# DVE's large two-operand operations in pieces of 512 columns, in a fused pair of graph layers

## The edit

Each of these DVE operations is issued as 4 pieces (2 for 1024 columns) of 512 columns; only the last piece raises the semaphore. In sweep 0 each piece leaves its own maximum in a new tile `m_p`, and `item_bounds` first reduces `m_p` to `m_t`.

```diff
+PIECE = 512
+        m_p = sb("m_p", [P, 2, N // PIECE], fp32)
 # item_value, sweep 1
-                    V.tensor_tensor(val[jj][:, 0:HALF], off[:, HALF:N], s1_all[:, HALF:N], ALU.add
-                                    ).then_inc(S["val_ready"], 1)
+                    for p in range(0, HALF, PIECE):
+                        ins = V.tensor_tensor(val[jj][:, p:p + PIECE], off[:, HALF + p:HALF + p + PIECE],
+                                              s1_all[:, HALF + p:HALF + p + PIECE], ALU.add)
+                    ins.then_inc(S["val_ready"], 1)
 # item_value, sweep 0
-                V.tensor_tensor_reduce(out=val[jj][:, :], in0=off[:, :], in1=s1_all[:, :], scale=1.0, scalar=-3e38,
-                                       op0=ALU.add, op1=ALU.max, accum_out=m_t[:, jj:jj + 1]
-                                       ).then_inc(S["val_ready"], 1)
+                for p in range(0, N, PIECE):
+                    q = p // PIECE
+                    ins = V.tensor_tensor_reduce(out=val[jj][:, p:p + PIECE], in0=off[:, p:p + PIECE],
+                                                 in1=s1_all[:, p:p + PIECE], scale=1.0, scalar=-3e38,
+                                                 op0=ALU.add, op1=ALU.max, accum_out=m_p[:, jj, q:q + 1])
+                ins.then_inc(S["val_ready"], 1)
 # item_bounds
                 dve.wait_ge(S["val_ready"], i + 2)
+                dve.wait_ge(order, o.n)
+                n = o.mark(V.tensor_reduce(m_t[:, :], m_p[:, :, :], AX.X, ALU.max))
+                dve.wait_ge(order, n)
 # item_leaky
-                V.scalar_tensor_tensor(out=q[:, 0:w], in0=val[jj][:, 0:w], scalar=SLOPE, in1=q[:, 0:w],
-                                       op0=ALU.mult, op1=ALU.add).then_inc(S["leaky_ready"], 1)
+                for p in range(0, w, PIECE):
+                    ins = V.scalar_tensor_tensor(out=q[:, p:p + PIECE], in0=val[jj][:, p:p + PIECE], scalar=SLOPE,
+                                                 in1=q[:, p:p + PIECE], op0=ALU.mult, op1=ALU.add)
+                ins.then_inc(S["leaky_ready"], 1)
 # flush
-                V.tensor_tensor(go[:, :, :], go[:, :, :], xo[:, :, :], ALU.add).then_inc(S["res_ready"], 1)
+                for k in range(0, 8, PIECE // C):
+                    ins = V.tensor_tensor(go[:, k:k + PIECE // C, :], go[:, k:k + PIECE // C, :],
+                                          xo[:, k:k + PIECE // C, :], ALU.add)
+                ins.then_inc(S["res_ready"], 1)
```

## What the kernel has to compute

```python
# x [8, 2048, 256] f32, adj [8, 2048, 2048] int32
h   = relu(layernorm(x))
idx = first 25 neighbours of each row of adj (by lowest number)
agg = max over idx of h[idx]
x   = x + relu(concat(h, agg) @ W0 + b0)

h   = relu(layernorm(x)) @ W1
s1, s2 = h @ a[:256], h @ a[256:]
e   = leaky_relu(s1[:, None] + s2[None, :], 0.4)
att = softmax(where(adj > 0, e, -1e20), axis=1)      # over the rows i
x   = x + gelu(att @ h)
```

## Where the time went without the edit

| | before |
|---|---|
| median of 3 runs | 4732.03 us |
| profiled execution, its time | 4722.63 us |
| its span | 4720.8 us |
| POOL busy | 3483.3 us (74%) |
| DVE busy | 3577.8 us (76%) |
| PE, ACT busy | 2725.3 us (58%), 2345.1 us (50%) |
| chain that ended last | POOL 59%, issue 18%, DVE 6%, PE 4% |
| POOL L358, the gathers, x3200 | 3482.6 us, 1088 ns each; 966.0 us "issue" before them |
| DVE L699, blocked add of 2048, x120 | 273.4 us, 2279 ns each |
| DVE L717, leaky step of 2048, x120 | 273.5 us, 2280 ns each |
| DVE L695, blocked add of 1024, x120 | 145.5 us, 1213 ns each |
| DVE L717, leaky step of 1024, x120 | 145.8 us, 1215 ns each |
| DVE L734, residual add of 2048, x16 | 36.4 us, 2277 ns each |

### Profiler output for the unedited kernel

The page is one execution under the profiler, slowest core; times in us unless marked ns, Lnnn a source line. Parts: engine busy times, 40 slices in busy tenths (PEclk is TensorE's granted clock), DMA queues, the critical chain, the costliest instruction groups (busy, mean ns, idle before and its releaser), DMA issues.

```text
span 4720.8 us, 42983 instructions
## 1 busy us (share of the span) xinstructions
PE 2725.3 (58%) x13568; PEld 2053.9 (44%) x13568; DVE 3577.8 (76%) x6299; ACT 2345.1 (50%) x2505; POOL 3483.3 (74%) x3205
## 2 busy tenths in 40 slices
PE   2333355556656665565655665556665566555668
PEld 1222234445444444444444544445444445444456
DVE  5666677777877777877777878777787777777776
ACT  3222255544554455544555545554455545554368
POOL 4777778777877777777787777877787777877710
PEclk9555567777666777767766777667766777666779
DMA  5555544565445655456544565446545565445522
GB/s 182 163 172 171 179 138 155 176 198 182 153 153 177 196 161 170 148 189 197 160 155 158 182 196 164 157 154 199 182 145 166 166 201 177 152 147 162 151 77 67
DMA packets 397897, 776.16 MB, mean 164 GB/s; under 512 B 64739, under 2 KB 245862, under 8 KB 381286
## 3 DMA queue, kind: packets, MB, share of 16 engines
q0 software_dynamic: 153600, 419.64, 29.0%
q1 hardware_dynamic: 244070, 353.77, 22.9%
HBM read 689.26 MB, written 83.89 MB: 164 GB/s over the span
## 4 chain that ended last, share of the span: by engine, by line
POOL 59%; issue 18%; DVE 6%; PE 4%; DMA 2%; ACT 2%; POOLq 0%; ACTq 0%; DVEq 0%
POOL gb L358 59%; DMA gb<-h_table,idx 2%; DVE gb L639 2%; PE ps_av L873 2%; DVE hl L639 2%; PE ps_l L901 1%; PE ps_t L896 0%; DVE cand L611 0%; DVE top L608 0%; PE ps_l L902 0%; DVE top L620 0%; DVE wt L614 0%; ACT lk L430 0%; ACT gb L430 0%; ACT gb L437 0%
## 5 line engine op out<-in xcount | busy, mean ns | idle before, releaser
L358 POOL DMA_INDIRECT gb<-h_table,idx x3200 | 3482.6, 1088 | 1028.7 <-issue 966.0
L873 PE MATMUL ps_av<-hz,lk 128*128 128x256 f32 x3840 | 1195.8, 480 | 262.4 <-DVE hz L727 261.9
L639 DVE TENSOR_REDUCE hl<-gb 128x256 f32<-128x3328 f32 x128 | 736.6, 5754 | 598.6 <-DMA gb<-h_table,idx 598.5
L873 PEld LDWEIGHTS ps_av<-hz,lk 128*128 128x128 f32 x3840 | 932.3, 249 | 523.2 <-issue 340.8
L639 DVE TENSOR_REDUCE gb<-gb 128x256 f32<-128x3328 f32 x128 | 750.5, 5864 | 84.8 <-DMA gb<-h_table,idx 84.5
L896 PE MATMUL ps_t<-cf,hl 128*128 128x128 f32 x512 | 132.1, 409 | 942.8 <-DVE hl L639 942.8
L901 PE MATMUL ps_l<-w,hcat 128*128 128x256 f32 x1024 | 471.7, 640 | 86.4 <-ACT hcat L471 86.4
L896 PEld LDWEIGHTS ps_t<-cf,hl 128*128 128x128 f32 x512 | 86.7, 207 | 989.4 <-issue 989.4
L471 ACT COPY hcat<-ps_t 128x512 f32<-128x512 f32 x128 | 75.0, 586 | 851.1 <-PE ps_t L896 851.1
L430 ACT ACTIVATE lk<-val,s2p 128x2048 f32<-128x2048 f32 (+1 forms) x240 | 379.4, 1581 | 235.9 <-PE ps_av L873 235.9
L374 ACT ACTIVATE sg<-ps_c 128x2048 bf16<-128x2048 bf16 x128 | 240.1, 1876 | 430.6 <-PE ps_c L853 413.4
(11 more groups left out here) (95 smaller groups left out, 3810.8 us busy)
## 6 DMA issues: line engine op xcount, KB each, us to landing
ad<-in_adj SPq DMA_DIRECT2D x128, 1024.0 KB
edge<-edges_t SPq DMA_DIRECT2D x128, 512.0 KB
gb<-h_table,idx POOLq DMA_INDIRECT x3200
edges_t<-stage SPq DMA_DIRECT2D x32, 1024.0 KB, 6.2
xl<-in_x SPq DMA_DIRECT2D x128, 128.0 KB
hl<-h_table SPq DMA_DIRECT2D x128, 128.0 KB
x_rows<-x SPq DMA_DIRECT2D x128, 128.0 KB
xo<-x_rows SPq DMA_DIRECT2D x16, 1024.0 KB
```

Of the source, the lines that this page charges most:

```text
L358: pool.indirect_dma_start(gb[c][:, s + (c > 0), :], None, table[tb], bass.IndirectOffsetOnAxis(idx[u][:, k:k + 1], 0)).then_inc(gathered[c ...
L639: V.tensor_reduce(dst, gb[c][:, :, :].rearrange("p k c -> p c k"), AX.X, ALU.max).then_inc(maxed[c], 1)
L873: ins = T.matmul(ps_av[:, k * C:(k + 1) * C], lk_of(jj, u, drain)[:, k * P:(k + 1) * P], hz[jj][:, :], start=False, stop=False)
```

## On the chip

Run time went down by 6.6%.

The kernel with the change takes 4418.06 us (median of 4 runs, 4413.37 to 4423.09); the kernel before took 4731.26 us (median of 4). The ratio is 0.9338, 95% interval 0.9324 to 0.9353: 6.6% faster. The profiled execution took 4413.37 us.

What follows compares the result with a forecast made beforehand. Until the drain, POOL's stream of 3200 gathers was taken to bound the kernel. From 4732 us, 313 saved on POOL, 40 taken back by DVE and 8 for the drain gave 4467; predicted 4465 us, range 4405 to 4560.

Steps and rivals of the forecast that it cites:

- POOL sets the time, and DVE waits for it: Until the drain, POOL's 3200 gathers and the issue gaps before them fill 4449 us, and DVE waits for what they bring.
- A gather is held once, to the end of the operation: A gather starting inside a two-operand DVE operation lasts until about 0.82 us after its end; the next operation does not hold it.
- 313 us off POOL: POOL's saving from shorter holds in both sweeps, 56 steps each: 263 + 50 = 313 us.
- 4.7 us from each step of sweep 0: POOL's saving in each of 56 sweep 0 steps, from 6.8 us held now to 2 us: 263 us in all.
- 0.9 us from each of sweep 1: POOL's saving in each of 56 sweep 1 steps, from 1.7 us held now: 50 us in all.
- 1.5 gathers independently: Some 1.5 gathers meet each operation of 2048 columns, held 0.3 us on average: 0.5 us each, 2 us a step.
- DVE takes back 40 us: In sweep 0 DVE cannot quite follow POOL's shorter steps, which adds 40 us to the time.
- sweep 0 steps of 34 us: From sweep 0 steps of 38.0 us DVE can follow to about 34 us, not quite to POOL's 33.3.
- 1.6 us of added DVE work per step: Pieces, three more accumulator reads per blocked add and the new reduce add about 1.6 us of DVE per sweep 0 step.
- DVE's idle time at 5.8 us a step: DVE's idle time in a sweep 0 step before the change, as (33.4 + 9.5)/7.4 = 5.8 us.
- The drain lengthens by 8 us: The drain, which has no gathers, grows by some 8 us.
- The rival of the forecast: Extra DVE work and longer chains to PE and ACT make sweep 0 steps 38.4 us for 38.0: 4755 us; slower, chance 0.03.

## Review

### Why the prediction was right

The main cause: a gather on POOL that starts inside a DVE operation with two operands in SBUF is held until that operation ends, and POOL's stream of 3200 gathers sets the time. Cutting the operations of 2048 columns in four took 316.7 us out of the gathers (3482.6 to 3165.9 us), and the span fell by 309.2 us. With whole operations, but a leaky step of the same 2.28 us that reads one operand (it leaves out the 0.4 times the value), the kernel took 4531.76 us against 4724.66 us, and all 333 gathers that started inside that step lasted 0.94 to 0.96 us. That settles the mechanism.

The predicted time was 4465 us, in a range of 4405 to 4560; 4418.06 us was measured. Point by point:

- POOL sets the time, and DVE waits for it: right. Extra work on DVE alone, 1.3 us in each sweep 0 step of the kernel before, left the time at 4727.45 us (4728.18 us before it).
- A gather is held once, to the end of the operation, and gets its turn even between operations issued back to back: right for whole operations, too general for pieces. In the kernel before, the gathers held by these operations end 0.81 to 0.83 us after the operation. In the kernel after, most waiting gathers were let in at the next end of a piece, but some waited past one; the longest took 3.82 us. The Trainium skill states on its page "SBUF — State Buffer", section "Who interferes with whom", that a DVE instruction with two SBUF inputs contends with a GpSimd instruction that reads SBUF, and that one with at most one SBUF input, outside the 2-port perf modes, does not. The trace with the one-operand leaky step agrees, with 0.95 us per gather inside it.
- 313 us off POOL: right in sum (316.7 us), wrong in its parts, so the closeness of the sum is partly luck. I took 4.7 us from each step of sweep 0 and 0.9 us from each of sweep 1. Steps shrank by 5.39 us (38.15 to 32.76) and 0.19 us (32.56 to 32.37), and with pieces in sweep 1 alone the time did not move (4723.74 against 4724.66 us).
  - In sweep 0 I let each operation meet 1.5 gathers independently, 0.5 us each operation. 1.32 us are held in a step of four operations, 0.33 us each. Two pieces take 1.22 us (2181.57 to 2182.79) and a gather comes every 1.25 us, so once one has been let go at the end of a piece, the next tends to come at such an end too (read from the timeline at 2182.76 us, not tested by a run).
  - In sweep 1 I halved each hold. An operation of 1.21 us is shorter than the 1.25 us between gathers, so it holds at most one, and after the cut the next operation takes back what the first gave.
- DVE takes back 40 us: this is the step that failed; the gaps before the gathers grew by 4.9 us (1028.7 to 1033.6). The forecast had sweep 0 steps of 34 us, where POOL alone would allow 33.3, because DVE's idle time would run out. It charged 1.6 us of added DVE work per step, and 1.07 us were added (the accumulator reads overlap the next piece). And it put DVE's idle time at 5.8 us a step: that took two waits of DVE (33.4 and 9.5 us in a stretch of 7.4 steps) and left out a third, 8.3 us for the gathers of the first chunk. With it the idle time is (33.4 + 9.5 + 8.3)/7.4 = 6.9 us, DVE could have followed to 32.7 us even at the price of 1.6, and nothing would have been taken back. Over all sweep 0 steps DVE was idle 8.2 us of 38.15 (7.7 by the gaps between its instructions). POOL's waits for DVE's maxima grew only from 8.6 to 16.2 us. With about twice the added DVE work the kernel took 4421.16 us, ratio 0.9354 with an interval that overlaps that of the change.
- The drain lengthens by 8 us: 2.6 us were measured (209.5 to 212.1 us outside the gathers and the gaps before them).

The payment to DVE (40 us forecast, 4.9 measured) and the drain (8 and 2.6) account for nearly the whole miss of 47 us. The rival of the forecast, in which DVE's added work makes DVE the pace-setter and the kernel slower, at 4755 us, did not come: DVE is still idle 1.7 us in a sweep 0 step (2.4 by the gaps between its instructions).

Size matters on both sides. Pieces of 1024 columns took 4487.09 us, 2.43 us held in a sweep 0 step; pieces of 256 took 4442.92 us. Against pieces of 512, the latter lose in three ways: POOL waits for late maxima for 43.1 us instead of 16.2, the holds no longer shrink as the pieces do (gathers of 3170.5 us in all, 3165.9 with 512), and what lies outside the gathers and their gaps, mostly the drain, takes 220.6 us instead of 212.1. These shares are read from one trace each, and were not isolated by a run.

### What to carry to other kernels

When GpSimd issues indirect DMAs beside DVE, compare the durations of its instructions: those that start inside a DVE operation and end a fixed time after it (0.82 us here) are held by it. Here the operations with two operands in SBUF did that, and so did an f32 copy of 2048 columns, which has one: its gathers took 1.67 to 1.83 us instead of 0.95. If GpSimd is the pace-setter, cut the operations that last longer than its interval between instructions (here 2.28 us against 1.25 us). The shorter ones (1.21 us) can stay whole: cutting those gained nothing here. Stop before the pieces get too small: of 1024, 512 and 256 columns the middle size was fastest, and even about twice its price on DVE did not show clearly in the time (ratio 0.9354 against 0.9338, with overlapping intervals).

### What the runs showed that I had not expected

POOL is not let in at every boundary between pieces. I counted, over whole traces, the ends of pieces at which a waiting gather was let go, and those it waited past. With pieces of 512, leaky steps let it go 149 times and never passed it over, and blocked adds with an accumulator read between the pieces 89 times and never. The plain blocked adds of sweep 1 let it go some 30 to 38 times and passed it over 13 times, and the residual adds passed it over 5 times. With pieces of 256 the adds with the accumulator read still never passed it over (some 210 times let go), but leaky steps did at least 63 times (some 135 let go) and plain adds 43 times (some 40 let go). The counts move with the moment from which a gather is taken to be waiting (0.1 to 0.2 us after its start; with 0.1 us the 63 becomes 114); the zeros do not. The longest gather with pieces of 256 took 4.10 us. With pieces of 512 it took 3.82 us, longer than any gather of the kernel before (at most 3.09 us):

```profile
4030.71 2.49 DVE L747 TENSOR_TENSOR go<-go,xo 128x512 f32<-128x512 f32 x4
...
4031.40 3.82 POOL L360 DMA_INDIRECT gb<-h_table,idx  x1 [0.30 <-issue]
...
4033.12 1.29 DVE L698 TENSOR_TENSOR val<-nbt,s_all 128x512 f32<-128x512 bf16 x2
```

It was held to the end of the last piece of the blocked add that followed (4033.12 + 1.29 = 4034.41; 4031.40 + 3.82 - 0.82 = 4034.40). The prediction had rested on a single boundary where POOL was let in, the one between a residual add and a blocked add with an accumulator read at 2913.84 us in the kernel before. What decides between the two was not tried.
